# Scaled q/k splits, a negated row maximum, and the half probability sum on GpSimd

## The diff under test

q and k are both scaled by the fourth root of 1/128 when they are split, so that the scores come out scaled; the exponential then needs no scale. The row maximum is reduced with its sign turned and used as the exponential's bias directly, so that the operation that wrote nmax is gone. From batch 1 on the half sum moves from VectorE to GpSimd, where it stands first in the step; the full sum stays on VectorE and waits for it.

```diff
@@ -55,7 +55,7 @@
     TILES = B * S // NT
     TPT = NT // P
     BPT = NT // S
-    SCALE = float(DH) ** -0.5
+    ROOT = float(DH) ** -0.25
     G = E + 1
     GP = G + G % 2
     UNITS = B * NH
@@ -786,16 +784,16 @@
             def split_qk(b, g, u):
                 act.wait_ge(qk_made, u + 1)
                 wait(act, s_made, u - 1)
-                copy(qk_hi[:, g % 2], qk_ps[g % 2]).then_inc(qk_hi_done, 1)
+                nc.scalar.activation(qk_hi[:, g % 2], qk_ps[g % 2], ACT.Copy, scale=ROOT).then_inc(qk_hi_done, 1)
 
             def exponentials(b, g, u):
 
                 r = g % 2
                 wait(act, psum_done, u - 1)
-                act.wait_ge(nmax_done, u + 1)
+                act.wait_ge(smax_done, u + 1)
                 for t in range(TT):
                     e = nc.scalar.activation(probs[:, r, t, :], s_ps[r][:, t, :], ACT.Exp,
-                                             bias=nmax[:, r, t:t + 1], scale=SCALE,
+                                             bias=smax[:, r, t:t + 1], scale=1.0,
                                              accum_out=rsum[:, r, t:t + 1])
                 e.then_inc(exp_done, 1)
 
@@ -1056,14 +1054,13 @@
             nc.vector.tensor_scalar(ones[:], ident[:], 0.0, 1.0, ALU.mult, ALU.add).then_inc(ones_done, 1)
             def split_qk(b, g, u):
                 dve.wait_ge(qk_hi_done, u + 1)
-                lo(qk_lo[:, g % 2], qk_ps[g % 2], qk_hi[:, g % 2]).then_inc(qk_lo_done, 1)
+                nc.vector.scalar_tensor_tensor(qk_lo[:, g % 2], qk_ps[g % 2], ROOT, f32(qk_hi[:, g % 2]),
+                                               ALU.mult, ALU.subtract).then_inc(qk_lo_done, 1)
 
             def row_max(b, g, u):
                 r = g % 2
                 dve.wait_ge(s_made, u + 1)
-                nc.vector.tensor_reduce(smax[:, r, :], s_ps[r], AX_X, ALU.max).then_inc(smax_done, 1)
-                dve.wait_ge(smax_done, u + 1)
-                nc.vector.tensor_scalar(nmax[:, r, :], smax[:, r, :], -SCALE, None, ALU.mult).then_inc(nmax_done, 1)
+                nc.vector.tensor_reduce(smax[:, r, :], s_ps[r], AX_X, ALU.max, negate=True).then_inc(smax_done, 1)
 
             def row_inverse(b, g, u):
                 dve.wait_ge(exp_done, u + 1)
@@ -1152,7 +1149,8 @@
                 then_part(0)
                 turn(b, h, LAG["vals"], times_v)
                 then_part(1)
-                turn(b, h, LAG["qsum_p"], half_sum)
+                if not some:
+                    turn(b, h, LAG["qsum_p"], half_sum)
                 then_part(2)
                 turn(b, h, LAG["qsum_p"], full_sum)
                 then_part(3)
@@ -1364,6 +1362,13 @@
                                         f32(wq_hi[:, h].rearrange("p a c d -> p (a c d)")),
                                         ALU.subtract).then_inc(w_lo_done, 1)
 
+            def half_sum(b, g, u):
+                r = g % 2
+                pool.wait_ge(rinv_done, u + 1)
+                wait(pool, psum_done, u - 1)
+                nc.gpsimd.tensor_tensor(psum_half[:, r, :], probs[:, r, 0, :],
+                                        rinv[:, r, 0:1].to_broadcast([P, S]), ALU.mult).then_inc(half_done, 1)
+
             def split_psum(b, g, u):
                 r = g % 2
                 pool.wait_ge(psum_hi_done, u + 1)
@@ -1377,6 +1382,8 @@
                                         ALU.subtract).then_inc(o_lo_done, 1)
 
             def step(b, h):
+                if not (isinstance(b, int) and b == 0):
+                    turn(b, h, LAG["qsum_p"], half_sum)
                 turn(b, h, LAG["split"], split_values)
                 turn(b, h, LAG["qsum_p"], split_psum)
```

More of the change, by code:

```diff
@@ L133, in adaln_block @@
         smax = sb(early, "smax", [P, 2, TT])
-        nmax = sb(early, "nmax", [P, 2, TT])
         rsum = sb(early, "rsum", [P, 2, TT])
@@ L262, in adaln_block @@
         smax_done = sem("smax_done")
-        nmax_done = sem("nmax_done")
         exp_done = sem("exp_done")
```

## The program it belongs to

```python
b, s, _ = x.shape                        # 8, 256, 256
qkv = jnp.einsum('bsh,hf->bsf', x, w_qkv)
qkv = qkv.reshape(b, s, 3, N_HEADS, D_HEAD)
...
scores = jnp.einsum('bhqd,bhkd->bhqk', q, k) / jnp.sqrt(jnp.float32(D_HEAD))
probs = jax.nn.softmax(scores, axis=-1)
values = jnp.einsum('bhqk,bhkd->bhkd', probs, v)
...
out = jnp.einsum('bsf,fh->bsh', values, w_o)
```

## The kernel as it stood

| | |
|---|---|
| time, median of 3 runs | 845.55 us (845.36 to 846.12) |
| span of the profiled execution | 843.8 us |
| PE busy | 805.6 us (95%) |
| DVE busy | 665.8 us (79%) |
| ACT busy | 442.4 us (52%) |
| POOL busy | 258.4 us (31%) |
| DVE smax, row maximum, x128 | mean 684 ns |
| DVE nmax, its scaled negative, x128 | mean 669 ns |
| DVE qk_lo, x128 | mean 678 ns |
| POOL psum_lo, 128x256, x128 | mean 736 ns |
| DVE busy in 229 to 272 us (43 us) | 41.13 us |
| PE busy in 229 to 272 us | 43.00 us |

### Its profile

The page is one execution under the profiler, slowest core; times in us unless marked ns, Lnnn a source line. Parts: engine busy times, 40 slices in busy tenths (PEclk is TensorE's granted clock), DMA queues, the critical chain, the costliest instruction groups (busy, mean ns, idle before and its releaser), DMA issues.

```text
span 843.8 us, 16429 instructions
## 1 busy us (share of the span) xinstructions
PE 805.6 (95%) x5396; PEld 720.3 (85%) x5396; DVE 665.8 (79%) x1488; ACT 442.4 (52%) x1246; POOL 258.4 (31%) x321
## 2 busy tenths in 40 slices
PE   6787999999999999999999999789999999999996
PEld 5787999999999999999999999767677767777774
DVE  5999999999999999999999998869465445445444
ACT  3765666666666666666666676565542222222221
POOL 3666333333333333333333333365600000000000
PEclk9889999999999999999999999999999999999998
DMA  8431000000000000000000003500000000000000
GB/s 254 136 101 38 2 2 27 0 0 25 0 0 25 0 0 25 0 0 25 0 0 13 2 2 99 178 0 1 1 1 25 1 1 25 0 0 0 25 0 25
DMA packets 29263, 22.31 MB, mean 26 GB/s; under 512 B 1706, under 2 KB 28699, under 8 KB 29229
## 3 DMA queue, kind: packets, MB, share of 16 engines
q1 hardware_dynamic: 29229, 21.88, 8.4%
HBM read 19.78 MB, written 2.10 MB: 26 GB/s over the span
## 4 chain that ended last, share of the span: by engine, by line
PE 73%; DVE 18%; issue 4%; ACT 2%; SPq 1%; DMA 1%; DVEq 0%; POOL 0%; ACTq 0%
PE bank L474 67%; PE bank L668 3%; DVE qk_lo L955 2%; DVE smax L1064 2%; DVE psum L1084 2%; DVE psum_half L1076 1%; DVE nmax L1066 1%; DVE wo_lo L955 1%; PE bank L562 1%; PE bank L561 1%; DVE vals L1092 1%; SPq L414 1%; DMA wraw<-in_L_attn_w_o 1%; DVE h_next L1034 1%; PE bank L723 0%
## 5 line engine op out<-in xcount | busy, mean ns | idle before, releaser
L474 PE MATMUL bank<-h_hi,wq_hi 128*128 (+1 forms) x768 | 221.3, 288 | 2.9 <-DVE h_lo L955 2.9
L474 PE MATMUL bank<-h_hi,wq_lo 128*128 (+1 forms) x768 | 219.5, 286 | 0.0
L474 PE MATMUL bank<-h_lo,wq_hi 128*128 (+1 forms) x768 | 219.1, 285 | 0.0
L1370 POOL TENSOR_TENSOR psum_lo<-psum,psum_hi 128x256 fp32r<-128x256 f32 x128 | 94.2, 736 | 213.6 <-ACT psum_hi L778 213.6
L474 PEld LDWEIGHTS bank<-h_hi,wq_hi 128*128 128x128 f32 x768 | 149.8, 195 | 3.5 <-issue 3.3
L474 PEld LDWEIGHTS bank<-h_hi,wq_lo 128*128 128x128 f32 x768 | 149.6, 195 | 0.0
L474 PEld LDWEIGHTS bank<-h_lo,wq_hi 128*128 128x128 f32 x768 | 149.6, 195 | 0.0
L1376 POOL TENSOR_TENSOR o_lo<-vals,o_hi 128x256 fp32r<-128x256 f32 x128 | 96.3, 753 | 98.3 <-ACT o_hi L778 98.2
L797 ACT ACTIVATE probs<-bank,nmax 128x256 f32<-128x256 f32 x256 | 118.2, 470 | 2.8 <-DVE nmax L1066 2.7
L1297 DVE TENSOR_TENSOR fu<-fs,bank 128x512 f32<-128x512 f32 (+1 forms) x56 | 38.4, 686 | 84.4 <-PE bank L474 81.3
L778 ACT ACTIVATE qsum<-bank 128x256 f32<-128x256 f32 x128 | 48.8, 381 | 97.1 <-PE bank L562 96.6
(11 more groups left out here) (191 smaller groups left out, 1891.7 us busy)
## 6 DMA issues: line engine op xcount, KB each, us to landing
wraw<-in_L_attn_w_qkv SPq DMA_DIRECT2D x48, 128.0 KB, 2.7
x_ln<-in_L_attn_x SPq DMA_DIRECT2D x8, 256.0 KB, 3.2
wraw<-in_L_attn_w_o SPq DMA_DIRECT2D x16, 128.0 KB, 2.9
x_res<-in_L_attn_x SPq DMA_DIRECT2D x8, 256.0 KB, 2.6
out<-xn SPq DMA_DIRECT2D x4, 512.0 KB, 2.8
graw<-in_L_ffn_w_gate SPq DMA_DIRECT2D x2, 704.0 KB, 5.3
uraw<-in_L_ffn_w_up SPq DMA_DIRECT2D x2, 704.0 KB, 5.4
draw<-in_L_ffn_w_down SPq DMA_DIRECT2D x1, 1408.0 KB, 6.3
```

The source lines that it names most:

```text
L474: mm = nc.tensor.matmul(dst, lhs[k][i], rhs[k][j], start=start and k == 0 and m == 0, stop=stop and k == n - 1 and m == 2, skip_group_chec ...
L1370: nc.gpsimd.tensor_tensor(psum_lo[:, r, :], psum[:, r, :], f32(psum_hi[:, r, :]), ALU.subtract).then_inc(psum_lo_done, 1)
```

## Forecast, written ahead of the run

The prediction took TensorE to bound batches 1 to 6 and VectorE the stretches 24 to 90 and 522 to 544 us. Its sum was 845.5 - 1 - 4 - 0.5 = 840 us, range 835.5 to 844.5 us.

## On the chip

The edit saved 1.6% of the run time.

The changed kernel takes 832.08 us (median of 4 runs, 831.79 to 832.36) against 845.75 us for the kernel before (845.36 to 846.12): ratio 0.9836, 95% interval 0.9822 to 0.985. It is 13.7 us faster, and faster than the stated range allowed.

A forecast was written before the change was run, and what follows sets the result against it.

The forecast's parts named there:

- About 0.4 us for some ten heads: 4 us: Batch 0, 24 to 90 us: without nmax, wo_lo starts ahead of wq_lo and runs in about 0.3 us; 4 us gained.
- I count 1 us: Batches 1 to 6: TensorE sets the pace, so most of what leaves VectorE buys nothing; 1 us gained.
- the 2.2 us of such waits: Batches 1 to 6: VectorE, though 95% busy, delays TensorE by only 2.2 us in seven waits.
- most of VectorE's saving buys nothing: Batches 1 to 6: TensorE sets the pace at 3.84 us a head, so most work leaving VectorE gains no time.
- Together I count 0.5 us gained: 522 to 544 us, five VectorE-bound heads: nmax leaves, but the full sum waits for GpSimd's half sum; 0.5 us gained.
- the forecast of 0.7 us for each of five heads: 522 to 544 us, VectorE-bound: removing nmax takes 0.7 us off each head, before the half sum's cost on GpSimd.
- The fear that o_lo on GpSimd blocks the full sum in every head: Strongest way to end slower: 0.2 us net in some fifteen VectorE-bound heads, batch 0 gaining nothing; 848.5 us, slower 0.09.

## Looking back

### Why the prediction was wrong

The direction was right, and so was the mechanism in batch 0; the sizes were not. 5.5 us were forecast to be gained, from 845.5 to 840 us; 13.7 us were, to 832.08 us.

The main cause is the removal of nmax, the scaled negative of the row maximum: with that alone, the half sum left on VectorE, the kernel took 831.19 us (ratio 0.9817). And in batch 0, where most is gained, nmax cost its time mainly through an order. It used to delay the remainder of the output weights (wo_lo) on VectorE until GpSimd had begun the remainder of the attention weights (wq_lo); wo_lo then took 1.88 us instead of 0.42. With nmax kept and only wo_lo moved ahead of the row maximum, batch 0 from its third head on fell from 56.6 to 49.3 us; without nmax it takes 48.1.

- Batch 0, "About 0.4 us for some ten heads: 4 us". This is the step that failed most. The chain was read rightly: wo_lo slips in ahead of wq_lo, the half sum waits in its place with the reciprocal and v's product already done. But from the row maximum of the third head to batch 1's activations 8.5 us were gained. Ten heads, from row maximum to row maximum, gained 7.8 us, 0.78 us each, and the rest of the stretch another 0.7 us. Plain heads gained 0.57 us (5.08 to 4.51), not far from the forecast; heads that also carry modulation or layer-norm operations gained 0.35 to 1.4 us (5.68 to 4.26 at the most). The forecast priced one plain head and multiplied it.
- TensorE's clock is not what batch 0 gained by, though it fell to half there in three stretches of the profile before (a mean of 0.57 in 30 to 34, 40 to 44 and 57 to 61 us) and in none of the profile after. The kernel that keeps nmax and moves the half sum from batch 1 on has the code of the kernel before in batch 0 and its slow stretches in other heads (0.66 in 48 to 53 us, 0.57 in 72 to 76); its ten heads take the same times to within 0.04 us.
- Batches 1 to 6, "I count 1 us". 4.1 us were gained. Five loop turns gained 2.25 us, 0.45 us each (62.76 to 62.31), and no wait of TensorE for VectorE is left there. To count half of the 2.2 us of such waits that the prediction quoted was without ground: all of them went. The waits in these five turns came to 1.6 us, so 0.65 us of the gain is not accounted for. That most of VectorE's saving buys nothing held: its busy time fell by 90.9 us in all.
- The other 1.8 us of batches 1 to 6 came between the start of batch 1's activations and that of batch 2's, and a part of it was a thing that the prediction did not name. In the trace before, TensorE ran at half clock (1.2 GHz of 2.4) at that hand-over: 18 products took 3.92 us, and 2.42 us after. Four kernels part the two causes: the stretch took 62.83 us with nmax at half clock (before), 62.16 with nmax at full clock (wo_lo moved ahead in batch 0; 1.00 in 77 to 81 us), 61.88 without nmax at half clock (wo_lo held back in batch 0; 0.57 in 90 to 94 us) and 61.04 without nmax at full clock (after). So the clock was worth 0.7 to 0.8 us of the 1.8, nmax 1.0 to 1.1, by one profile of each.
- Batch 7, "Together I count 0.5 us gained". 1.8 us were. With nmax gone and the half sum on VectorE the stretch is 3.2 us shorter (92.43 to 89.27), close to the forecast of 0.7 us for each of five heads. The half sum on GpSimd gives 1.35 us of that back, where the forecast's 0.5 us in all implies some 3 us: this cost was the part that was mis-sized. The half sum on GpSimd took 0.61 us, for which the forecast had put 0.74.
- The fear that o_lo on GpSimd blocks the full sum in every head came true in most: from batch 1 on 93 of 115 took over 0.6 us, and the mean rose from 487 to 816 ns. It did not make the kernel slower, since without nmax VectorE has room under TensorE's 3.84 us a head: a loop turn takes 62.31 us with the half sum on either engine. With nmax kept, the same move of the half sum took 854.17 us (ratio 1.0084): then there is no room, and the loop turn grows from 62.76 to 63.8 us.

One term worked against the gain: up to the third head's row maximum the profile after took 0.65 us longer (27.99 to 28.64 us). That need not come from the change, since this time was 27.99 and 30.66 us in two kernels that have the same code there.

### What to carry to other kernels

Where VectorE and GpSimd both work from SBUF, an operation's price is its own time plus what it pushes behind the other engine: read the order in which the two reach SBUF, and try an order that puts the operations with two SBUF inputs into GpSimd's gaps before you remove or shorten anything. Handing VectorE's work to GpSimd is no relief while GpSimd's next operation blocks VectorE's next one; here it cost nothing in the loop only because another operation had left, and 1.35 us in the last batch. And price a stretch by its heads as the trace has them, with their extra operations, not by one plain head times their number.

### What was not expected of the hardware

The scaled negative of 128x2 values took 0.28 to 0.39 us in most heads of batch 0 when wo_lo ran ahead of the row maximum, and 0.62 to 0.72 us in most heads of the kernel before: a tiny VectorE operation waits for GpSimd as a large one does. Where GpSimd stood idle, in the second head of the kernel with nmax kept and the half sum on GpSimd, it took 0.17 us:

```profile
27.39 0.17 DVE L1066 TENSOR_SCALAR nmax<-smax 128x2 f32<-128x2 f32 x1
```

So most of its mean of 669 ns was waiting, and not all of VectorE's waiting left with it: with nmax gone and the half sum on VectorE, the half sum's mean rose from 555 to 742 ns, and VectorE lost 64.2 us of busy time where nmax had taken 85.7. GpSimd's product with a broadcast column took 0.61 us, its difference of two tensors of the same 128x256 shape 0.74 us.

TensorE's granted clock fell to half in short stretches of the kernel before; the second of these rows of its windows (start:end, length, busy us of PE, PEld, DVE, ACT, POOL, granted clock, DMA share, GB/s) holds one of them:

```profile
78.00:84.00 6.00, 4.09 (x32) 3.89 (x32) 5.86 (x11) 3.19 (x12) 3.73 (x4) 1.00 0.00 0
84.00:88.00 4.00, 3.62 (x18) 3.62 (x19) 3.83 (x10) 1.75 (x6) 0.82 (x2) 0.59 0.02 6
```

TensorE had been busy for 4.09 of 6 us ahead of it, and the slow clock met it just when it had work without a gap. In 30 to 34 us, in the heads of batch 0, the clock was low as well, and in the kernel with nmax kept and the half sum on GpSimd, which has the same code there, it was not (in turn):

```profile
30.00:34.00 4.00, 4.00 (x21) 4.00 (x21) 3.90 (x7) 2.19 (x7) 2.20 (x2) 0.57 0.23 65
...
30.00:34.00 4.00, 3.22 (x29) 3.13 (x28) 3.93 (x6) 2.85 (x8) 2.42 (x2) 1.00 0.49 134
```

The heads that the two stretches lie in, between the third and the fourth row maximum, took 4.66 and 4.69 us, so the clock cost them nothing; VectorE was busy for 3.90 and 3.93 of the 4 us. At the hand-over to batch 1, where TensorE had work without a gap, the clock did cost time: 0.7 to 0.8 us.
